# Four attention layers on eight cores: 4 KB runs for the transfers between partition groups, and VectorE's turn of the older tile at the head of its step

**Profile.** The page is one execution under the profiler, slowest core; times in us unless marked ns, Lnnn a source line. Parts: engine busy times, 40 slices in busy tenths (PEclk is TensorE's granted clock), DMA queues, the critical chain, the costliest instruction groups (busy, mean ns, idle before and its releaser), DMA issues.

```text
span 1680.5 us, 19046 instructions; the slowest of 8 cores (1660.5 to 1680.5 us)
## 1 busy us (share of the span) xinstructions
PE 1425.2 (85%) x6684; PEld 1027.3 (61%) x6684; DVE 1001.9 (60%) x1567; ACT 747.9 (45%) x1339; POOL 560.8 (33%) x506
## 2 busy tenths in 40 slices
PE   5999888999789879887789978877877679799997
PEld 4778877775555545553467754444543247678886
DVE  6237785624567676776455267767776835644453
ACT  2247773238435444444223444444543512445552
POOL 0246672120434443343112234443443311323220
PEclk9999999999999999997899999989998889889999
DMA  3500003320364656666642144566466552300102
GB/s 116 131 29 1 2 1 106 113 70 20 83 142 114 145 133 145 126 142 147 159 133 68 49 115 112 136 156 148 115 156 147 124 139 82 94 24 25 29 10 57
DMA packets 230094, 161.53 MB, mean 96 GB/s; under 512 B 15344, under 2 KB 212976, under 8 KB 229872
## 3 DMA queue, kind: packets, MB, share of 16 engines
q1 hardware_dynamic: 226848, 152.71, 37.4%
q10 hardware_dynamic: 3152, 7.61, 1.2%
HBM read 52.51 MB, written 7.08 MB: 35 GB/s over the span
## 4 chain that ended last, share of the span: by engine, by line
PE 51%; DVE 16%; SPq 14%; ACT 6%; DMA 5%; issue 5%; POOL 3%; ACTq 0%; DVEq 0%; POOLq 0%
SPq L442 14%; PE pvb L811 8%; DVE negmax L1354 7%; DMA ring<-ring 4%; PE scb L528 4%; ACT probs L1082 4%; PE scb L529 3%; PE scb L530 3%; PE scb L820 3%; PE scb L824 3%; PE scb L822 3%; PE pjb L528 3%; PE pvb L795 2%; PE pjb L529 2%; PE pjb L530 2%
## 5 line engine op out<-in xcount | busy, mean ns | idle before, releaser
L1515 POOL TENSOR_SCALAR probs<-probs,rinv 128x1024 f32<-128x1024 f32 (+2 forms) x312 | 296.8, 953 | 585.0 <-DVE rinv L1359 584.9
L811 PE MATMUL pvb<-ring,vals 128*64 128x512 f32 x768 | 224.4, 738 | 122.1 <-DMA ring<-ring 122.1
L1082 ACT ACTIVATE probs<-scb,negmax 128x1024 f32<-128x1024 f32 (+2 forms) x248 | 222.9, 899 | 210.0 <-DVE negmax L1354 209.2
L1472 POOL TENSOR_TENSOR wlow<-wraw,whigh 128x768 fp32r<-128x768 f32 x82 | 152.1, 1855 | 432.2 <-ACT whigh L912 432.0
L1354 DVE TENSOR_REDUCE negmax<-scb 128x1 f32<-128x1024 f32 (+2 forms) x248 | 234.6, 946 | 102.7 <-PE scb L747 82.5
L1385 DVE STREAM_TRANSPOSE ring<-probs 128x1024 f32<-128x1024 f32 x192 | 237.2, 1235 | 0.9
L811 PEld LDWEIGHTS pvb<-ring,vals 128*64 128x64 f32 x768 | 62.3, 168 | 260.1 <-DMA ring<-ring 134.1
L1378 DVE TENSOR_TENSOR x<-pvb,x 64x512 f32<-64x512 f32 (+1 forms) x77 | 50.2, 652 | 201.4 <-ACT x L1042 201.0
L528 PE MATMUL pjb<-xh,whigh 128*128 128x512 f32 x348 | 145.3, 417 | 27.8 <-ACT vals L958 13.0
L529 PE MATMUL pjb<-xl,whigh 128*128 128x512 f32 x348 | 137.8, 396 | 0.0
L530 PE MATMUL pjb<-xh,wlow 128*128 128x512 f32 x348 | 137.5, 395 | 0.0
(11 more groups left out here) (178 smaller groups left out, 2889.2 us busy)
## 6 DMA issues: line engine op xcount, KB each, us to landing
ring<-ring SPq DMA_DIRECT2D x768, 128.0 KB, 2.4
wraw<-wq_in SPq DMA_DIRECT2D x24, 384.0 KB, 4.6
wraw<-wo_in SPq DMA_DIRECT2D x24, 384.0 KB, 3.6
wraw<-wk_in SPq DMA_DIRECT2D x20, 384.0 KB, 3.1
wraw<-wv_in SPq DMA_DIRECT2D x20, 384.0 KB, 3.2
x_mid<-x ACTq DMA_DIRECT2D x12, 512.0 KB, 5.1
probs<-x_mid SPq DMA_DIRECT2D x12, 512.0 KB, 4.2
x<-xT_in SPq DMA_DIRECT2D x6, 512.0 KB, 10.3
```

What stands on the lines that cost most here:

```text
L811: mm = pe.matmul(pvb[half * D:(half + 1) * D, 0, :], vals[:, head // 2 % 2, kt, head % 2, :], keys, start=(kt < 2), stop=(kt >= QT - 2))
L1082: act.activation(prob_of(kind, g, t), score_of(kind, g, t), ACT.Exp, bias=negmax[:, g % COLS:g % COLS + 1], accum_out=rsum[:, g % COLS:g % ...
L1472: pool.tensor_tensor(wlow[:, slot], wraw[:, slot], whigh[:, slot].bitcast(F32), ALU.subtract) \
L1515: pool.tensor_scalar(prob, prob, rinv[:, g % COLS:g % COLS + 1], 1.0, ALU.mult, ALU.mult) \
```

**Old kernel.**

| what | value |
|---|---|
| time, median of 3 runs | 1678.35 us (1678.29 to 1682.87) |
| the profiled execution's own time | 1682.39 us |
| its span, slowest core (core 2) | 1680.5 us (cores 1660.5 to 1680.5) |
| PE busy | 1425.2 us (85%) |
| DVE busy | 1001.9 us (60%) |
| ACT busy | 747.9 us (45%) |
| POOL busy | 560.8 us (33%) |
| chain that ended last, by engine | PE 51%, DVE 16%, SPq 14%, ACT 6%, DMA 5%, issue 5%, POOL 3% |
| the moves | 768 transfers of 128.0 KB, 2.4 us from issue to landing |
| DMA packets under 2 KB | 212976 of 230094 |
| keys' rests (L1286, DVE) in the two dense layers | 40, 750 ns each |

**Computes.**

```python
x = x + _L1_conv_ref(_gn(x), ...)   # logits get relative position terms
x = x + _L2_conv_ref(_gn(x), ...)
# in each, per head (N = 1024 positions, hd = 64):
attn = softmax(einsum('bqc,bkc->bqk', q * scale, k) + ..., axis=-1)
out = einsum('bqk,bkc->bqc', attn, v)
```

**Modification.** A turned tile is written with the square index b (of 32 partitions) outermost in the row, then key tile k, tile of the group t and query i, where before k was outermost. What one transfer carries is then one run of 1024 floats (4 KB) per partition at both ends, where it was 8 runs of 512 B. There are still 16 transfers of 128 KB for a group. The value product reads its 512 columns as 4 pieces of 128. On VectorE the turn of the tile two steps back comes ahead of `fill` (keys' rests) and `reduce` (maximum of the new tile) in each step of the dense layers.

```diff
         def flipped_tile(g):
-            spread = ring[:, flip_slot(g // GROUP), :].rearrange("p (b t i) -> p b t i", t=GROUP, i=SQUARE)
-            return spread[:, :, g % GROUP, :]
+            spread = ring[:, flip_slot(g // GROUP), :] \
+                .rearrange("p (b k t i) -> p k b t i", b=SQUARES, k=QT, t=GROUP)
+            return spread[:, :, :, g % GROUP, :]
 
         def move_from(group, a, b):
-            blocks_of = ring[a * SQUARE:(a + 1) * SQUARE, flip_slot(group), :] \
-                .rearrange("p (k b c) -> p k b c", k=QT, b=SQUARES)
-            return blocks_of[:, :, b, :]
+            return ring[a * SQUARE:(a + 1) * SQUARE, flip_slot(group), b * TOK:(b + 1) * TOK]
 
         def move_to(group, a, b):
-            keys = ring[b * SQUARE:(b + 1) * SQUARE, key_slot(group), :].rearrange("p (k q) -> p k q", k=QT)
-            return keys[:, :, a * P:(a + 1) * P]
+            return ring[b * SQUARE:(b + 1) * SQUARE, key_slot(group), a * TOK:(a + 1) * TOK]
+
+        def key_tile(group, kt):
+            return ring[:, key_slot(group), :].rearrange("p (a k c) -> p a k c", a=SQUARES, k=QT)[:, :, kt, :]
...
-                        keys = ring[:, key_slot(group), kt * HALF:(kt + 1) * HALF]
-                        mm = pe.matmul(pvb[half * D:(half + 1) * D, 0, :], vals[:, head // 2 % 2, kt, head % 2, :], keys,
-                                       start=(kt < 2), stop=(kt >= QT - 2))
+                        mm = pe.matmul(pvb[half * D:(half + 1) * D, 0, :], vals[:, head // 2 % 2, kt, head % 2, :],
+                                       key_tile(group, kt), start=(kt < 2), stop=(kt >= QT - 2))
...
                         out_add(u.out_of(s - 1))
+                    if kind == 1 and 0 <= s - TURN[kind] < u.tiles:
+                        flip(s - TURN[kind])
                     fill(s)
                     if kind and s < u.tiles:
                         reduce(s)
-                    if 0 <= s - TURN[kind] < u.tiles:
-                        if kind == 1:
-                            flip(s - TURN[kind])
-                        else:
-                            low_parts(s - TURN[kind])
+                    if kind != 1 and 0 <= s - TURN[kind] < u.tiles:
+                        low_parts(s - TURN[kind])
```

**Forecast.** VectorE's loop in the dense layers was to become the limit: 752 us of steps plus 62 us make 814 against 763 us, 51 us more, plus some 6 us for output splits, giving 1735 us, range 1712 to 1762.

**Outcome.** Slower: a run takes 1.7% more time than it did.

The changed kernel took 1708.1 us (1708.09 and 1708.17) where the kernel before takes 1678.3 to 1682.9: ratio 1.0168, 95% interval [1.0141, 1.0195]. Its median over four runs is 1727.87 us, because two of them were disturbed by a lower TensorE clock on the cores of one die; all that follows compares undisturbed runs. The profiled execution took 1708.09 us, with spans of 1697.7 to 1706.2 us; rows are of core 4, the slowest.

A forecast was written before the change was run, and what follows sets the result against it.

The forecast's parts named there:

- the length of the new loop: VectorE in both dense layers: 2.72 us plus the 1.24 us turn, 3.96 us per step, 752 us for 190 steps.
- this trade: Dense layers: earlier turns nearly end VectorE's 178.5 us wait in the value product's additions; gain already inside the sum.
- Additions and keys' rests: VectorE, dense layers: 47 additions of 0.69 us and 40 keys' rests of 0.75 us add 62 us.
- Output splits: VectorE's output splits, hidden by idle time before, would add some 6 us on top, an estimate.
- The issue: Moves of turned tiles: sixteen issues per group stay at their rate, 0.66 us each.
- the landing: Moves of turned tiles: the 2.43 us from issue to landing would shorten by some tenths of a us.
- Strided writes and reads: Turned tile written and value product read in other strides; both priced at zero.
- A group was to last about 17 us: Dense layers: a group lasts about 17 us against 13 us of moves, so the loop itself becomes the limit.
- The outcome in which both the issue and the turn would become much cheaper: With 4 KB runs: turn near half, loop near 3.4 us, moves' wait gone, about 1640 us; faster by over 0.3%: 0.05.

**Why the prediction was right in its direction and too high in its size.**

The forecast was 1735 us, 57 us slower, in a range from 1712; the kernel took 1708.1 us, about 28 us slower. The mechanism held: the turn left the time in which VectorE waits for the exponential and joined the loop of a tile. The step that failed is the largest term of the sum, the length of the new loop: 3.96 us per tile in the sum, 3.75 us in the trace.

**The main cause.** The turn moved from where VectorE waits anyway into the loop of a tile. VectorE runs its instructions in order; the reciprocal of a tile needs its exponential, which needs its maximum. Behind the maximum, a 1.23 us turn lies beside ScalarE's 1.21 us exponential and adds little to the loop. At the head, the loop is reciprocal, turn, maximum, exponential, and every tile pays for it: 3.75 us per tile instead of 2.62 at VectorE's full pace. VectorE's idle time ahead of the reciprocals went from 35 to 244 us. With the order changed alone the kernel took 1707 us, with the layout changed alone it was 0.8% faster than before; halving the turn in 176 of the 192 tiles saved 74 us at the head and 19 us behind the maximum. That the order is the cause is shown, not argued.

**Why it costs 28 us and not 1.13 us times 190.** Before, the dense layers did not run at full pace: the transfers of a group (sixteen issues at 0.66 us each and 2.4 us to landing) came late, and VectorE stood 191.8 us ahead of the 48 additions of the value product. The earlier turns and the slower loop bring that wait to 53.5 us, of which 36 are the two last additions of each layer, behind the last turn. The forecast held this trade rightly: it compared the new loop with the old average of 4.0 us, not with the old full pace. In the two dense layers the time from first to last turn went from 763.1 to 796.7 us.

**Steps that failed, by size.**

- *The new loop was put at 3.96 us per tile; it is 3.75.* This is the large one: 0.21 us times 190 is 40 us. The sum added a whole turn (1.24 us) to a loop of 2.72 us, and both terms were too large. The 2.72 us are TensorE's pace and not VectorE's. They came from steps of layer 1 in which TensorE runs six matmuls of a projection and six of scores, 0.227 us from one to the next, and the maximum began when the last of its scores had ended (709.55 and 0.39 are 709.94; the maximum follows at 709.98):

```profile
709.55 0.39 PE L747 MATMUL ptb<-ml,sa 128*128 128x512 f32 x1
...
709.82 0.16 DVE L1359 RECIPROCAL rinv<-rsum 128x1 f32<-128x1 f32 x1 [0.18 <-ACT probs L1082]
```

  Wherever in a plain step of layer 1 (no addition, no keys' rests) the maximum began 0.16 us behind the reciprocal's start, its last matmul had ended 0.03 to 0.04 us before it. Where the scores lay ready, as here in layer 2, it began 0.08 us behind, and the loop took 2.62 us (from the maximum at 1111.86 to the next at 1114.48):

```profile
1111.78 0.16 DVE L1359 RECIPROCAL rinv<-rsum 128x1 f32<-128x1 f32 x1 [0.18 <-ACT probs L1082]
1111.86 1.21 DVE L1354 TENSOR_REDUCE negmax<-scb 128x1 f32<-128x1024 f32 x1
1112.98 1.24 DVE L1385 STREAM_TRANSPOSE ring<-probs 128x1024 f32<-128x1024 f32 x1
```

  In the changed kernel TensorE's 2.72 us fit into a longer loop, so only VectorE's 2.62 count. And a turn adds not its duration but the distance to the next start: in the changed kernel one starts at 1120.80 and the maximum at 1121.95, 1.15 us later, though the turn's row says 1.23. 2.62 and 1.15 are 3.77 us, within 0.02 of the measured loop. The distance is shorter because VectorE's next instruction can start some 0.08 us before the one ahead has ended. The Trainium skill says of this, in "VectorE: DVE Perf Modes", section "Two Vector instructions with no wait between them", that a held instruction starts only when every earlier one of VectorE has finished, and that, by a model, the quadrants (groups of 32 partitions) where the operands begin decide which one is held. The trace agrees that both kinds occur: turns start 0.08 us before the reciprocal's end, and of two turns behind an addition one waits for the whole of it (the addition of 0.70 us at 1132.58, the turn at 1133.30) and one does not (0.69 us at 1148.85, the turn at 1149.46).
- *Additions and keys' rests were put at 62 us; they took 84.* 796.7 less 190 times 3.75 leaves 84 us. An addition costs its step more than its 0.69 us, since ScalarE reads the first half only behind the exponential: from reciprocal to reciprocal a step with one addition takes 4.91 to 5.18 us, and the one between the reciprocals at 1131.96 and 1137.13 takes 5.17, 1.42 more than a plain one. A step with two keys' rests takes 5.30 to 5.46 us, about what their 1.5 us say. This term was 22 us too low and hid half of the first error, which is luck.

```profile
1132.58 0.70 DVE L1378 TENSOR_TENSOR x<-pvb,x 64x512 f32<-64x512 f32 x1 [0.45 <-ACT x L1042]
1133.30 1.25 DVE L1385 STREAM_TRANSPOSE ring<-probs 128x1024 f32<-128x1024 f32 x1
1134.58 1.23 DVE L1354 TENSOR_REDUCE negmax<-ptb 128x1 f32<-128x1024 f32 x1
1137.13 0.16 DVE L1359 RECIPROCAL rinv<-rsum 128x1 f32<-128x1 f32 x1 [1.33 <-ACT probs L1082]
```

- *Output splits (VectorE takes the low parts of the layer's output, line L1390) were to come out of hiding, 6 us.* They did not. In program order they follow the maximum, so they lie where the turn used to lie, in the exponential's time. The timeline after, in layer 1, shows a split of 1.37 us and then a reciprocal with no wait noted; from the reciprocal before, at 804.38, it is 3.74 us, as in a step without a split:

```profile
806.72 1.37 DVE L1390 TENSOR_TENSOR x_low<-x,xh 128x1024 fp32r<-128x1024 f32 x1
808.12 0.16 DVE L1359 RECIPROCAL rinv<-rsum 128x1 f32<-128x1 f32 x1
```

- *The stretch between the dense layers was taken as unchanged; it gave 8 us back.* From the last turn of layer 1 to the first of layer 2 it was 155.3 us and is 147.3. About half is the moves' end: before, the value product of the last group but one began 3.9 us behind the last turn, on a late transfer, and now 0.1 us behind it.

Together: 57 less 40, plus 22, less 6, less 8 is 25 us; the span of the slowest core in the two profiles grew by 25.7 us.

**Steps that held.** The issue was expected to keep its rate and the landing to gain some tenths: 0.617 to 0.592 us and 2.4 to 2.3 us, the latter at the low end of what was expected. The Trainium skill, in "DMA: Bandwidth & Descriptors", section "Why small descriptors are slow (HBM only)", says that transfers from SBUF to SBUF do not suffer from small descriptors as those of HBM do, and here the trace agrees: with runs of 4 KB in place of 512 B the landing changed by 0.1 us. Strided writes and reads were priced at zero, and with the layout alone turns kept 1.235 us and a value product at full granted clock its 3.65 us. A group was to last about 17 us; four steps of 4.19 are 16.8. The outcome in which both the issue and the turn would become much cheaper had no part: turns kept 1.23 us, and an issue went from 0.617 to 0.592 us only. (Its own terms, 190 times 3.4 and 62 us for the rest, give some 1625 us and not the 1640 that it named.)

**What to carry to other kernels.**

Before moving an instruction of an in-order engine, look at what its engine would do in its place. An instruction that lies in a wait for another engine costs little there, unless something waits for its result, and its length in every round once it stands on the loop's path. Count the new loop by distances between starts in the trace, not by durations, from a stretch in which no other engine sets the pace, and compare it with the old average, which holds the waits that the slower loop will swallow. A change of two halves should be tried by halves: here the layout was a gain of 0.8% that the order both hid and outweighed.

**What the runs showed of the hardware.**

The wait for transfers cost TensorE more than its length. In the 7 us of idling before a late value product in layer 2 of the kernel before, the granted clock was 0.62, and in the product 0.59, so for much of it at the lower of its two levels, 1.2 GHz; the product took 6.07 us. In layer 1 the same sixteen matmuls, behind work without a break, took 3.65 us at 1.00. The windows (length, PE busy and count, granted clock, DMA share, GB/s):

```profile
1091.00:1098.00 7.00, 0.00 (x0) 0.62 0.89 196
1098.00:1104.00 6.00, 6.00 (x17) 0.59 0.66 170
1104.00:1110.00 6.00, 6.00 (x28) 1.00 0.86 195
712.50:716.30 3.80, 3.80 (x18) 1.00 0.00 0
```

So a late transfer of some microseconds also made the next product 2.4 us longer. Transfers beside the product do not explain it: in the six microseconds behind it they moved more (195 GB/s for 170), and TensorE ran at 1.00. Over the kernel the value products were busy for 224.4 us before and 197.9 us in the changed kernel, where TensorE waits for transfers 33 us and not 122.
